# Phase units: ratios copied from PSUM to SBUF before the scans, and a second PSUM buffer for the rounded turns

### What does this kernel compute?

```python
phi = k_val[..., None] * theta
re_k, im_k = jnp.cos(phi), jnp.sin(phi)
den = jnp.cumsum(p_w[..., 0], axis=1)
num_re = jnp.cumsum(p_w[..., None] * re_k, axis=1)
num_im = jnp.cumsum(p_w[..., None] * im_k, axis=1)
inv = lax.rsqrt(jnp.maximum(den, 0.0001)); inv = (inv * inv)[..., None, None]
s_re, s_im = num_re * inv, num_im * inv
out_re = jnp.sum(s_re * qr + s_im * qi, axis=-1)
out_im = jnp.sum(s_im * qr - s_re * qi, axis=-1)
y = silu(out_re * gain_re + out_im * gain_im) @ W_out
```

### Which lines change?

ScalarE copies each group's ratios from PSUM banks 2 and 3 to one of two new SBUF slots (`ratio_out`), and both scans of a unit read the slot. All four groups use banks 2 and 3 in turn; TensorE waits for the copy of the group before. Banks 4 and 5 become the second buffer of the rounded turns, so that `rounded` of unit n waits for the turn of unit n - 2 rather than n - 1 (for unit 1 it waits for the last projection's copy out of the banks). The arena grows by 2,048 columns.

```diff
-        ARENA = 29704
+        ARENA = 31752
+        ratios = take(2 * S).rearrange("p (r n) -> p r n", r=2)
-        whole = PS[:, 0:2].bitcast(mybir.dt.int32)
+        whole_ring = [PS[:, 0:2].bitcast(mybir.dt.int32), PS[:, 4:6].bitcast(mybir.dt.int32)]
@@ ScalarE, rounded
-                if n >= 1:
-                    act.wait_ge(turn_ready, nth(seq, turn_ready, n))
+                if n == 1:
+                    act.wait_ge(z_sb, nth(seq, z_sb, NPROJ))
+                if n >= 2:
+                    act.wait_ge(turn_ready, nth(seq, turn_ready, n - 1))
                 u = NMG * g + mg
-                act.activation(whole, zdup[:, g].rearrange("p (b n) -> p b n", b=2), ACT.Copy,
+                act.activation(whole_ring[n % 2], zdup[:, g].rearrange("p (b n) -> p b n", b=2), ACT.Copy,
                                scale=theta[:, u:u + 1]).then_inc(turn_rounded, 1)
@@ ScalarE, phase_units
+                def ratio_out(g):
+
+                    act.wait_ge(ratio_psum, nth(seq, ratio_psum, g + 1))
+                    if g >= 2:
+                        act.wait_ge(num_ready, nth(seq, num_ready, 5 + g))
+                    act.activation(ratios[:, g % 2], PS[:, 2:4].rearrange("p b n -> p (b n)"), ACT.Copy)\
+                        .then_inc(ratio_sb, 1)
+
                 rounded(seq, 1)
+                ratio_out(0)
                 for n in range(NUNIT):
+                    if n == 1:
+                        ratio_out(1)
+                    if n in (8, 9):
+                        ratio_out(n - 6)
@@ VectorE, turn
-                                             theta[:, u:u + 1], whole, ALU.mult, ALU.subtract)\
+                                             theta[:, u:u + 1], whole_ring[n % 2], ALU.mult, ALU.subtract)\
@@ VectorE, units
-                    flat = PS[:, 2 + 2 * (n % 2):4 + 2 * (n % 2)].rearrange("p b n -> p (b n)")
                     dve.wait_ge(trig_ready, nth(seq, trig_ready, n + 1))
                     if mg == 0:
-                        dve.wait_ge(ratio_psum, nth(seq, ratio_psum, 2 * c + n % 2 + 1))
+                        dve.wait_ge(ratio_sb, nth(seq, ratio_sb, 2 * c + n % 2 + 1))
...
-                        dve.tensor_tensor_scan(g[:, a], flat, trig_ring[n % 3][:, a], 0.0, ALU.mult, ALU.add)\
+                        dve.tensor_tensor_scan(g[:, a], ratios[:, n % 2], trig_ring[n % 3][:, a], 0.0, ALU.mult, ALU.add)\
@@ TensorE, spread_ratio
-                    elif g >= 2:
-                        pe.wait_ge(num_ready, nth(seq, num_ready, 5 + g))
+                    else:
+                        pe.wait_ge(ratio_sb, nth(seq, ratio_sb, g))
                     for hf in range(2):
-                        last = pe.matmul(PS[:, 2 + 2 * (g % 2) + hf], groupof[:, g],
+                        last = pe.matmul(PS[:, 2 + hf], groupof[:, g],
                                          p3[0:96, HALF * hf:HALF * hf + HALF], start=True, stop=True)
```

More of the change, by code:

```diff
@@ L382, in build @@
         ratio_psum = sem("ratio_psum", NGROUP)
+        ratio_sb = sem("ratio_sb", NGROUP)
         num_re_ready = sem("num_re_ready", NUNIT)
```

### What does the profiler show before the change?

One profiled execution on the slowest core, in us unless ns is written; L12 is line 12 of the kernel. 1 busy time (PEld: TensorE's weight loads), 2 busy tenths in 40 slices (PEclk: granted clock), 3 DMA queues, 4 the chain that ended last, 5 costly groups with the idle time before them and its releaser, 6 DMA issues.

```text
span 2722.3 us, 23160 instructions
## 1 busy us (share of the span) xinstructions
PE 1971.1 (72%) x6952; PEld 953.2 (35%) x6952; DVE 2098.3 (77%) x2622; ACT 1313.7 (48%) x1900; POOL 1075.9 (40%) x570
## 2 busy tenths in 40 slices
PE   6883698835988369883698737987379874788647
PEld 2351243512435024441343413444144441434314
DVE  5769967699676986769867798676986769777796
ACT  4246651466515655157541575415754167532674
POOL 2326613266142561425514264042640427403273
PEclk9896899968999679996899968999689986899878
DMA  3002010020100201001010110101001020010200
GB/s 110 1 1 62 0 33 1 1 62 0 33 1 8 54 1 32 1 21 41 1 33 0 32 31 1 33 1 40 22 1 33 0 59 3 1 32 1 62 0 16
DMA packets 34908, 58.63 MB, mean 22 GB/s; under 512 B 5888, under 2 KB 25472, under 8 KB 34752
## 3 DMA queue, kind: packets, MB, share of 16 engines
q1 hardware_dynamic: 34752, 56.78, 8.0%
HBM read 14.82 MB, written 8.39 MB: 9 GB/s over the span
## 4 chain that ended last, share of the span: by engine, by line
DVE 41%; PE 35%; issue 11%; POOL 6%; ACT 6%; SPq 1%; DVEq 0%; DMA 0%; POOLq 0%; ACTq 0%
DVE arena L1199 12%; PE PS L1310 10%; PE PS L1301 7%; PE PS L1338 6%; DVE arena L1130 5%; PE PS L1506 4%; DVE hT L1199 3%; DVE stats L857 2%; DVE arena L1116 2%; DVE arena L993 2%; POOL arena L555 2%; PE PS L1449 2%; POOL rstd L532 1%; PE PS L1422 1%; ACT h L608 1%
## 5 line engine op out<-in xcount | busy, mean ns | idle before, releaser
L1577 PE MATMUL PS<-arena,phasesum 128*64 128x512 f32 x832 | 339.9, 821 | 326.2 <-POOL arena L579 258.2
L555 POOL TENSOR_TENSOR arena<-arena 128x1024 f32<-128x1024 f32 x96 | 225.6, 2353 | 623.8 <-DVE arena L989 493.2
L579 POOL TENSOR_TENSOR arena<-arena 128x1024 f32<-128x1024 f32 x104 | 245.2, 2358 | 247.6 <-DVE arena L1199 247.6
L1199 DVE TENSOR_TENSOR_SCAN arena<-PS,arena 128x1024 f32<-128x1024 f32 x144 | 320.8, 2267 | 0.3
L1577 PEld LDWEIGHTS PS<-arena,phasesum 128*64 128x64 f32 x832 | 89.5, 188 | 513.5 <-POOL arena L579 292.5
L888 DVE TENSOR_TENSOR arena<-arena 128x1024 f32<-128x1024 f32 x168 | 203.1, 1236 | 74.5 <-ACT arena L639 64.8
L608 ACT ACTIVATE h<-xs,neg_mr,rstd 128x256 f32<-128x256 f32 x192 | 99.6, 589 | 320.7 <-DVE neg_mr L870 320.7
L581 POOL TENSOR_TENSOR arena<-arena 128x1024 f32<-128x1024 f32 x104 | 245.3, 2359 | 0.0
L529 POOL TENSOR_TENSOR veps<-mv,eps 128x4 f32<-128x4 f32 x66 | 13.2, 200 | 559.2 <-DVE mv L863 559.2
L750 ACT ACTIVATE PS<-arena,theta 128x1024 int32<-128x1024 f32 x128 | 142.7, 1115 | 177.9 <-DVE arena L1130 177.9
L1338 PE MATMUL PS<-arena,headsum 128*32 128x512 f32 x672 | 189.9, 616 | 38.0 <-DVE arena L888 28.0
(11 more groups left out here) (177 smaller groups left out, 4381.7 us busy)
## 6 DMA issues: line engine op xcount, KB each, us to landing
arena<-arena SPq DMA_DIRECT2D x64, 256.0 KB, 3.6
arena<-arena SPq DMA_DIRECT2D x128, 128.0 KB, 2.7
x_in<-in_x_dram SPq DMA_DIRECT2D x9, 1024.0 KB, 6.0
out_dram<-arena SPq DMA_DIRECT2D x8, 1024.0 KB, 5.3
wqkv<-in_Wqkv_dram SPq DMA_DIRECT2D x1, 768.0 KB, 6.6
kernelof<-const_kernelof_dram SPq DMA_DIRECT2D x1, 512.0 KB, 5.9
log_time<-const_dist_dram SPq DMA_DIRECT2D x1, 512.0 KB, 7.2
xs<-in_W_in_q_dram SPq DMA_DIRECT2D x1, 512.0 KB, 8.5
```

What stands on the lines that cost most here:

```text
L555: pool.tensor_tensor(prods[:, u % NPROD], prods[:, u % NPROD], prods[:, (u - 1) % NPROD], ALU.add)\
L579: pool.tensor_tensor(g[:, 0], g[:, 0], qpT[:, 2 * mg], ALU.mult).then_inc(prod_re, 1)
L1199: dve.tensor_tensor_scan(g[:, a], flat, trig_ring[n % 3][:, a], 0.0, ALU.mult, ALU.add)\
L1577: mm = pe.matmul(PS[a:a + 64, 6 + hf], phasesum[:], num_ring[m % NNUM][:, part, HALF * hf:HALF * hf + HALF], start=(mg == 0 and part == 0) ...
```

### How fast was the old version?

| | |
|---|---|
| median of 3 runs | 2722.27 us (2718.96 to 2726.31) |
| profiled execution | time 2724.13 us, span 2722.3 us |
| busy, of the span | VectorE 77%, TensorE 72%, ScalarE 48%, GpSimd 40% |
| chain that ended last | VectorE 41%, TensorE 35%, issue 11%, GpSimd 6%, ScalarE 6% |
| the scans L1199, x256 | about 2.27 us each, on the chain with 12% and 3% of the span |
| the turns L1130, x128 | 160.7 us, mean 1255 ns; 23.5 us idle ahead of them, for L750 |
| the rounding L750 on ScalarE, x128 | 142.7 us, mean 1115 ns |
| GpSimd's products L579 and L581, x256 | mean of the largest groups 2358 and 2359 ns |

### What did the forecast say?

VectorE was taken to bound the middle of the phase stage; scans and products in series would add 50.8 us per sequence, 406 us in eight, to 2722 us, giving 3128 us, range 3065 to 3190 us.

### Faster or slower?

Slower: a run takes 13.9% more time than it did.

The changed kernel takes 3099.48 us (median of 4 runs, 3098.78 to 3101.32) against 2720.82 us for the kernel before (4 runs): 1.1389 times as long, 95% interval 1.1369 to 1.1409. The spans of the two profiled executions, 3097.6 and 2722.3 us, differ by 375.3 us, 46.9 us for each of the eight sequences.

A forecast was written before the change was run, and what follows sets the result against it.

The forecast's parts named there:

- the engines exclude each other by whole instructions: Phase stage: scans reading only SBUF and GpSimd's products take turns, as in the preparation before; 50.8 us more per sequence.
- The doubt: Units of the phase stage: a scan, reading at half pace, does not exclude GpSimd; about 2700 us, faster given 0.06.
- The sum: Whole kernel: 50.8 us more per sequence, 406 us in eight, added to 2722 us, giving 3128 us.
- the pair of one scan and one product: Phase stage: scan of 2.1 us and product of 2.35 us one after the other, 32 of each per sequence.
- the stretch: First scan to last product of a sequence: 142.4 us with scans and products in series, against 92.1 us before.
- The other terms: Per sequence: 0.5 us for a later start; turns hidden beside products, four copies of about 1.1 us mostly in ScalarE's free time.
- the case without exclusion: Phase stage: only the turn waits, 23.5 us, and some waits at the third group's ratios go; about 2700 us, faster 0.06.

### Why was the prediction right, and where its sum was off?

**Main cause.** The kernel became 13.9% slower (3099.5 against 2720.8 us) because the scan now reads both of its tensors from SBUF, and in that form a scan on VectorE and a product on GpSimd that reads SBUF cannot run at the same time. With the copies and that operand's move alone, and neither the banks nor the buffers of the turns changed, the kernel took 3097.6 us, 1.138 times the kernel before. With the copies made but the scans left on PSUM it took 2725.4 us, no measurable difference. With both of GpSimd's products of a unit cut to 16 of 1,024 columns the changed kernel took 2717.2 us, and with one of the two cut, in a single run, 2879.4 us. The scans write SBUF in every one of these kernels, and GpSimd's products read and write it; what decides is the scan's second input in SBUF.

**That the engines exclude each other by whole instructions was right.** It was read from the preparation ahead of the units, where a VectorE operation of 1.23 us took 3.25 us beside GpSimd and ended 1.09 us after it. GpSimd's own operation there started at 887.16 and had itself waited for the VectorE operation ahead, which ended at 888.16 (timeline, kernel before):

```profile
885.26 2.90 DVE L1153 TENSOR_TENSOR arena<-arena 128x1024 f32<-128x1024 f32 x1
```

The changed kernel shows the same in the units: a scan that is running keeps its pace while the product that follows waits, 4.24 us for what takes 2.36 us beside scans from PSUM; later the scans wait in turn. A product of 16 columns takes 0.22 us beside the turn and 2.12 us beside a scan. The Trainium skill, in "SBUF — State Buffer", section "Who interferes with whom", says that a VectorE instruction with two SBUF inputs contends with a GpSimd instruction that reads SBUF. In its section "SBUF: two separate sides" it says that whichever of the two starts first has the way for the whole instruction. The traces agree, by the 2.12 us and 4.24 us just given. No run here has a GpSimd instruction that does not read SBUF, so that part of the condition is not shown.

**The doubt, that the slow pace of a scan might let GpSimd through, was unfounded.** A scan takes 2.15 to 2.27 us where a plain operation on as many elements takes about 1.23 us, and it shuts GpSimd out for all of it.

**The sum was a little high: 406 us forecast, 379 us measured.** The term that was mis-sized is the pair of one scan and one product, which follow one another 32 times per sequence and were put at 2.1 + 2.35 = 4.45 us; the products in the steady stretch start 4.30 us apart. A product that waits behind a scan ends only 2.15 us after it, where it takes 2.35 us from a free start: about 0.2 us of its time passes while it waits. Over 32 pairs and eight sequences that is 38 us less. From the first scan at 999.50 to the end of the last product at 1136.98 the stretch is 137.5 us, against 142.4 us forecast and 92.1 us before.

**The other terms** were small. The first scan starts 9.14 us after the first turn, 8.85 us before: 0.3 us later, forecast as 0.5 us. What the sum left out is the end of the stage, from the last product to the first residual: 7.0 us, 6.0 us before. TensorE's last head sums there run at a granted clock of 0.63, partly at its level of 1.2 GHz, where they had 1.00 before. In the changed kernel TensorE had nothing to do for 6.9 us ahead of them; in the kernel before it had worked for 10 us without a gap. Together, with 137.5 - 92.1 = 45.4 us for the stretch: 45.4 + 0.3 + 1.0 = 46.7 us per sequence, about 373 us in eight, of the 375.3 us between the spans of the two profiled executions. Two of the records behind the clock, one at each level:

```profile
1134.27 1.11 PE L1593 MATMUL PS<-hT,phasesum 128*64 128x512 f32 x1 [6.92 <-POOL arena L581]
...
1138.53 0.59 PE L1593 MATMUL PS<-hT,phasesum 128*64 128x512 f32 x1
```

**Apart from the contention the change gained nothing, and the prediction was too generous there.** For the case without exclusion it took it that the turn waits, 23.5 us, and some waits for the third group's ratios would go, for about 2700 us. With the contention nearly gone (both products cut) the changed kernel still has units of 5.56 us, where the kernel before had 5.55 us, and 24.6 us of turn waits. Those waits are the first two turns of each sequence, 2.16 and 0.78 us in the kernel before: they stand at the start of the stage and not at a missing buffer. In between, VectorE never waited; two scans and a turn filled the 5.55 us.

**The kernel before paid this price already, and not only in the preparation.** The small product of the denominators, which reads SBUF twice, ran on VectorE beside a GpSimd product, and so did two operations behind the last scan. Timeline, kernel before:

```profile
910.80 2.34 POOL L581 TENSOR_TENSOR arena<-arena 128x1024 f32<-128x1024 f32 x1
912.28 1.14 DVE L1177 TENSOR_TENSOR arena<-arena 128x256 f32<-128x256 f32 x1
...
995.89 2.37 POOL L581 TENSOR_TENSOR arena<-arena 128x1024 f32<-128x1024 f32 x1
...
996.84 2.58 DVE L1213 SCALAR_TENSOR_TENSOR arena<-arena 128x512 f32<-128x512 f32 x2
```

Timeline of the changed kernel with both products cut to 16 columns:

```profile
910.32 0.43 DVE L1194 TENSOR_TENSOR arena<-arena 128x256 f32<-128x256 f32 x1
...
994.18 1.29 DVE L1229 SCALAR_TENSOR_TENSOR arena<-arena 128x512 f32<-128x512 f32 x2
```

The same operations take 0.43 us there and not 1.14, and 1.29 us and not 2.58. So the 3.5 us by which that kernel is faster than the kernel before say nothing for the change: they can come from these two places, which the small products relieve. An operation whose time is far above that of its like is the sign to look for.

### What carries over to other kernels?

Before moving an operand of a VectorE operation from PSUM to SBUF, look at what the operation's other input is and what GpSimd does meanwhile. If both inputs come to lie in SBUF and GpSimd reads SBUF at that time, count the two engines as one, and add their times; with one operand left in PSUM the scans and the turns here ran beside GpSimd at their full pace. A second buffer is worth only the waits that the trace shows at that buffer in the steady stretch, and waits that occur twice per sequence, at its start, are not such waits.

### What did the runs show of the hardware that was not expected?

- The way is handed over cheaply. In the steady stretch scan and product alternate strictly, and each adds 2.15 us, less than the 2.27 and 2.36 us of their records without contention, so two that exclude each other cost 4.30 us and not 4.63 us. That start-up is hidden behind the other's work would fit this; no run here separates it.
- The wait does not shrink with what the waiting instruction has to do: a GpSimd product of 16 columns waited out a scan, 2.12 us instead of 0.22 us.
